# Delta stage: of every eight heads, the last one's key features move from VectorE to GpSimd

## The diff under test

GpSimd makes the key features of heads 7, 15, 23 and 31 of an item, four operations in 32; VectorE makes the other 28. GpSimd's copies of the job stand in fixed places of its step: after the memset, after `finish`, after `keep`, after `divide`. A new semaphore, `last_feat`, tells TensorE and ScalarE of them. The semaphore `stored` of another stage is now only made where that stage stores; nothing in the work of that stage differs.

```diff
+        def windows(t, i):
+
+            a = t[:, i, 0:F]
+            return bass.AP(a.tensor, a.offset, [a.ap[0], [1, 2], a.ap[1]])
+
+        def key_features(eng, item, V, i):
+
+            unit = 2 * V + i
+            t = y[(V // 4) % 2]["k"]
+            return eng.tensor_tensor(feat["k"][:, unit % RING, :, :], t[:, unit % HS, 2:2 + F].unsqueeze(1).broadcast_to([P, 2, F]),
+                                     windows(t, unit % HS), ALU.mult)
...
+            def last_key_features(item, part):
+
+                V = 4 * part + 3
+                head = UNITS * item + 2 * V
+                if begun(head - RING):
+                    pool.wait_ge(turned, count(head - RING, 1, 2))
+                pool.wait_ge(j_ready, count(item, NJ, J_USES.index(f"k{part}") + 1))
+                pool.nop(nofuse=True)
+                key_features(pool, item, V, 1).then_inc(last_feat, 1)
...
                     pool.memset(solved[u][:, :, :], 0.0).then_inc(cleared, 1)
+                if live(0):
+                    last_key_features(s, 0)
                 if live(3):
                     finish(s - 3)
+                if live(0):
+                    last_key_features(s, 1)
                 if live(1):
                     keep(s - 1, 0, 1 - u)
+                if live(0):
+                    last_key_features(s, 2)
                 if live(2):
                     divide(s - 2, 0)
+                if live(0):
+                    last_key_features(s, 3)
...
             def k_features(item, V, i):
 
-                unit = 2 * V + i
-                t = y[(V // 4) % 2]["k"]
-                dve.tensor_tensor(feat["k"][:, unit % RING, :, :], t[:, unit % HS, 2:2 + F].unsqueeze(1).broadcast_to([P, 2, F]),
-                                  windows(t, unit % HS), ALU.mult).then_inc(k_feat, 1)
+                key_features(dve, item, V, i).then_inc(k_feat, 1)
...
-                        if live(phase):
+                        if live(phase) and (2 * V + i + 1) % HS != 0:
                             k_features(item, V, i)
...
                     if begun(sub - 2):
-                        act.wait_ge(q_feat if name[0] == "q" else k_feat, count(sub - 2, HS))
+                        if name[0] == "q":
+                            act.wait_ge(q_feat, count(sub - 2, HS))
+                        else:
+                            act.wait_ge(k_feat, count(sub - 2, HS - 1))
+                            act.wait_ge(last_feat, count(sub - 2))
...
                     pe.wait_ge(q_feat, count(head))
-                    pe.wait_ge(k_feat, count(head))
+                    if (unit + 1) % HS == 0:
+                        pe.wait_ge(last_feat, (UNITS // HS) * item + unit // HS + 1)
+                    else:
+                        pe.wait_ge(k_feat, (UNITS - UNITS // HS) * item + (unit + 1 - unit // HS))
```

More of the change, by code:

```diff
@@ L575, in sign_projection @@
         ps_o = [bank(f"ps_o{u}") for u in range(2)]
-        ln_done, rstd_done, xt_turned, xt_ready, o_done, added, stored = (sem(n) for n in (
-            "ln_done", "rstd_done", "xt_turned", "xt_ready", "o_done", "added", "stored"))
+        ln_done, rstd_done, xt_turned, xt_ready, o_done, added = (sem(n) for n in (
+            "ln_done", "rstd_done", "xt_turned", "xt_ready", "o_done", "added"))
         loaded = [sem(f"loaded{u}") for u in range(2)] if load is not None else []
+        stored = sem("stored") if store is not None else None
         block = ctx.enter_context(nc.Block())
@@ L1008, in delta_attention @@
         ps_e = [bank(f"ps_e{u}") for u in range(2)]
-        (loaded, blank, stats_done, rstd_done, norm_saved, h_ready, h_redone, j_done, j_ready, q_feat, k_feat, kept, turned, copied,
+        (loaded, blank, stats_done, rstd_done, norm_saved, h_ready, h_redone, j_done, j_ready, q_feat, k_feat, last_feat, kept, turned, copied,
          g_done, gram_ready, qk_ready, lanes_in, lane_done, eps_ready, e_done, den_sum, den_ready,
          o_ready, stats2_done, rstd2_done, final, stored, cleared) = (sem(n) for n in (
-             "loaded", "blank", "stats_done", "rstd_done", "norm_saved", "h_ready", "h_redone", "j_done", "j_ready", "q_feat", "k_feat", "kept", "turned", "copied",
+             "loaded", "blank", "stats_done", "rstd_done", "norm_saved", "h_ready", "h_redone", "j_done", "j_ready", "q_feat", "k_feat", "last_feat", "kept", "turned", "copied",
              "g_done", "gram_ready", "qk_ready", "lanes_in", "lane_done", "eps_ready", "e_done",
@@ L1203, in stats_of @@
                     dve.bn_aggr(norm[w][:, j, 0:2], stats[:, j, :]).then_inc(stats_done, 1)
-            def windows(t, i):
-                a = t[:, i, 0:F]
-                return bass.AP(a.tensor, a.offset, [a.ap[0], [1, 2], a.ap[1]])
             def wait_for_features(item, V):
```

## The computation

```python
def _mul_roll_repeat(x):
    return jnp.concatenate([x * jnp.roll(x, i, axis=-1) for i in range(1, N_ROLL + 1)], axis=-1)   # N_ROLL = 2
...
qkvb = jnp.einsum('sbm,om->sbo', h, W_qkvb).reshape(slen, bsz, N_HEAD, 3 * D_HEAD + 1)
hq = qkvb[..., :D_HEAD]
hk = qkvb[..., D_HEAD:2 * D_HEAD]
...
hk = jnp.concatenate([jax.nn.relu(hk), jax.nn.relu(-hk)], axis=-1)
hq = jnp.concatenate([jax.nn.relu(hq), jax.nn.relu(-hq)], axis=-1)
hk = _mul_roll_repeat(hk)
hq = _mul_roll_repeat(hq)
hk = hk / hk.sum(-1, keepdims=True)
hq = hq / hq.sum(-1, keepdims=True)
...
def step(W, inp):
    q_t, k_t, v_t, b_t = inp
    v_old = jnp.einsum('bhd,bhdv->bhv', k_t, W)
    new_v = b_t * (v_t - v_old)
    W = W + jnp.einsum('bhd,bhv->bhdv', k_t, new_v)
    out_t = jnp.einsum('bhd,bhdv->bhv', q_t, W)
    return (W, out_t)
_, outs = lax.scan(step, W0, (qs, ks, vs, bs))
```

## Baseline

| | |
|---|---|
| median of 3 runs | 4221.97 us (4218.80 to 4223.07) |
| profiled execution | 4220.35 us, its span 4218.5 us |
| busy over the span | TensorE 3621.9 us (86%), VectorE 3108.4 (74%), ScalarE 2354.8 (56%), GpSimd 1715.1 (41%) |
| delta stage, about 1570 to 3520 us | VectorE busy 1794.7 of 1950 us, TensorE 1705.7, ScalarE 1228.9, GpSimd 485.8 |
| query features L1221, key features L1228 | 1024 each; 485 and 419 ns in the mean |

### Profiler output for the unedited kernel

How to read it: one execution, slowest core, us unless ns; L and a number is a source line. 1 busy time by engine, 2 the same in 40 slices (tenths; PEclk the granted TensorE clock), 3 DMA queues, 4 the chain that set the end, 5 groups by cost and what they waited for, 6 DMA issues and landing times. The chain is left out here.

```text
span 4218.5 us, 156547 instructions
## 1 busy us (share of the span) xinstructions
PE 3621.9 (86%) x55223; PEld 2598.4 (62%) x55223; DVE 3108.4 (74%) x11539; ACT 2354.8 (56%) x6928; POOL 1715.1 (41%) x2544
## 2 busy tenths in 40 slices
PE   5879999999999977898899889888898885677776
PEld 5646666666666655666666666666666664445454
DVE  5745555555555576999999999999999995555556
ACT  3546666666666555666666666666666652233332
POOL 3436666666666640222222222222222223333334
PEclk9979999999999999999999999999999997899889
DMA  3000000000000013222222221222212222000001
GB/s 106 0 0 1 1 0 0 0 0 0 0 0 0 1 38 61 46 43 43 43 38 46 43 45 35 46 43 43 44 37 47 43 44 54 1 0 0 0 0 41
DMA packets 354300, 108.90 MB, mean 26 GB/s; under 512 B 291640, under 2 KB 344400, under 8 KB 353744
## 3 DMA queue, kind: packets, MB, share of 16 engines
q1 hardware_dynamic: 351456, 100.17, 11.3%
q10 hardware_dynamic: 2288, 1.18, 0.1%
HBM read 54.09 MB, written 47.19 MB: 24 GB/s over the span
## 5 line engine op out<-in xcount | busy, mean ns | idle before, releaser
L720 POOL TENSOR_SCALAR soft_probs<-soft_probs,soft_inv 128x128 f32<-128x128 f32 (+1 forms) x1024 | 765.7, 765 | 381.8 <-DVE soft_inv L762 381.8
L1382 ACT COPY delta_featT<-delta_ps_f 128x512 f32<-128x512 f32 x1024 | 580.9, 618 | 404.9 <-PE delta_ps_f L1497 404.6
L818 ACT ACTIVATE soft_probs<-soft_probs,soft_neg_max 128x128 f32<-128x128 f32 (+1 forms) x1024 | 452.4, 444 | 341.4 <-DVE soft_neg_max L778 341.3
L756 DVE COPY soft_probsT<-soft_ps_t 128x768 f32<-128x768 f32 x256 | 245.1, 958 | 477.5 <-PE soft_ps_t L896 477.5
L1497 PE MATMUL delta_ps_f<-const_ident,delta_feat_k 128*128 128x128 f32 x2048 | 424.7, 289 | 129.3 <-DVE delta_feat_q L1221 64.2
L1221 DVE SCALAR_TENSOR_TENSOR delta_feat_q<-delta_y_q 128x256 f32<-128x256 f32 x1024 | 497.0, 485 | 24.7 <-ACT delta_y_k L1408 22.6
L1228 DVE TENSOR_TENSOR delta_feat_k<-delta_y_k 128x256 f32<-128x256 f32 x1024 | 429.2, 419 | 0.0
L1497 PE MATMUL delta_ps_f<-const_ident,delta_feat_q 128*128 128x128 f32 x2048 | 394.6, 275 | 0.2 <-issue 0.2
L1482 PE MATMUL delta_ps_j<-w_delta_qkvb,delta_hT 128*128 128x512 f32 x768 | 387.1, 612 | 0.5 <-ACT delta_hT L1399 0.5
L1320 DVE TENSOR_TENSOR delta_products<-delta_solved,delta_coeff 128x31 f32<-128x31 f32 (+15 forms) x992 | 374.4, 377 | 5.9
L1318 DVE TENSOR_TENSOR delta_solved<-delta_solved,delta_products 128x31 f32<-128x31 f32 (+15 forms) x992 | 355.0, 358 | 22.9 <-issue 14.4
(11 more groups left out here) (283 smaller groups left out, 8120.0 us busy)
## 6 DMA issues: line engine op xcount, KB each, us to landing
delta_lanes<-scratch_gram SPq DMA_DIRECT2D x64, 272.0 KB, 3.8
scratch_solved<-delta_solved SPq DMA_DIRECT2D x64, 256.0 KB, 3.3
delta_inverse<-scratch_solved SPq DMA_DIRECT2D x256, 64.0 KB, 2.3
scratch_gram<-delta_gram SPq DMA_DIRECT2D x128, 68.0 KB
scratch_gram<-delta_gram SPq DMA_DIRECT2D x256, 34.0 KB, 2.2
scratch_before<-residual SPq DMA_DIRECT2D x32, 128.0 KB, 1.8
scratch_after<-residual SPq DMA_DIRECT2D x256, 16.0 KB, 1.5
residual<-scratch_after SPq DMA_DIRECT2D x32, 128.0 KB, 2.1
```

Of the source, the lines that this page charges most:

```text
L720: pool.tensor_scalar(probs[w][:, i, cols], probs[w][:, i, cols], inv[w][:, i, j:j + 1], None, ALU.mult).then_inc(probs_ready, 1)
L818: mm = act.activation(probs[w][:, i, cols], probs[w][:, i, cols], ACT.Exp, scale=-1.0, bias=neg_max[w][:, i, j:j + 1], accum_out=sums[w][: ...
L1382: act.copy(featT[i][:, :, :].rearrange("p n (c s) -> p c n s", c=2)[:, :, :, 0:L], ps_f[i][:, :].rearrange("p (c n s) -> p c n s", c=2, s= ...
```

## Timing with the edit

The edit cost 0.84% of the run time.

The changed kernel takes 4257.05 us in the median of 4 runs (4255.66 to 4257.53), against 4221.80 us (4 runs): ratio 1.0084, 95% interval 1.0067 to 1.0101, 35 us slower. The profiled execution spans 4254.9 us. All runs counted are fast ones: one of the ten with the four key features left out was slow, 4487.90 us at a granted clock of 0.778 where the others have about 0.96, and is not counted.

The account below looks back on a forecast made before the run. The prediction took VectorE to bound the delta stage: 64 us put back by collisions less 42 us saved, net +22 us, gives 4243 us, within 4212 to 4264; chance of slower by over 0.2% 0.70.

Parts of the forecast that it names:

- VectorE bounds the stage: Delta stage: VectorE is the bounding engine, busy 565 of 600 us, against TensorE 534 and GpSimd 154.
- The collision: Delta stage: each new two-input GpSimd operation holds up a two-input VectorE operation about 0.50 us; 128 of them, 64 us.
- The saving: Delta stage: VectorE loses four key features an item at 0.33 us each, 1.3 us an item, 42 us over 32 items.
- the wait ahead of the DMA: VectorE's 1.34 us wait for the lanes: the key feature removed just ahead only lengthens it, coming out near even or dearer.
- GpSimd's order adds little: After GpSimd's layer norm: key features can be there when TensorE wants them, about a microsecond later; occasional TensorE waits.
- The rival: New operations fall into VectorE's idle time and one-input work, keeping most of 42 us: about 4185 us; faster, chance 0.17.

## Afterwards

### Why the prediction was right on the side, and where its sum was wrong

The main cause: GpSimd's key features stop VectorE's two-input operations, and what the move takes off VectorE gives nothing back. The same GpSimd operations added to the kernel before, with VectorE's own work unchanged and nobody waiting for the results, made it 44 us slower (4260.08 against 4216.12 us). With the four key features of an item left out and no GpSimd operation in their place, the kernel took 4212.89 against 4216.12 us.

- **VectorE bounds the stage: right.** With 16 of 32 key features an item made by nobody, the kernel took 4124.63 us instead of 4216.61.
- **The collision: right in kind, too large in size.** The prediction took 0.50 us for each of 128 operations, 64 us, from two collisions with GpSimd's layer norm (VectorE operations on 128x31 of 0.71 us instead of 0.21). Measured it is 44 us, 0.34 us each: in the trace three of an item's four operations stretch a VectorE operation by about 0.4 us (0.82 us instead of 0.41 on 128x255), and the first meets VectorE waiting for a DMA. When GpSimd wrote the tile by memsets without reading, that operation took 0.41 us again and the kernel 4216.83 us, the time of the kernel before.
- **The saving: this is the step that failed.** The prediction took 4 x 0.33 us an item, 42 us, as a gain. Leaving the four out gained 3 us by the medians and 1 us by the ratio of the runs, 0.9997, whose interval (0.9987 to 1.0007) includes no gain at all. The distance from start to start of an operation is what it occupies, not what the engine gains without it. Three of the four stood between two dependent operations of the triangular solve and filled the second one's wait (0.22 us gained, not 0.33); the fourth stood ahead of a wait for a DMA, which grew from 1.46 to 1.95 us an item (38.0 and 50.6 us over 26); and VectorE's stream got a new pause of 1.5 us a loop turn. The prediction saw the wait ahead of the DMA, but did not take its share out of the sum.
- **GpSimd's order adds little: right.** In the memset kernel TensorE and ScalarE wait for GpSimd as in the changed one, and it is no slower than the kernel before and some 4 us slower than the one in which nobody makes the four.
- **The sum, and the luck in it.** Forecast: 64 - 42 = +22 us, 4243 us. Measured: +35 us. A stall 20 us smaller and a saving 39 us smaller than forecast stand against each other, and only their difference shows in the total. That the total still came near is partly luck, and so is the side: the stall as measured with the saving as forecast would give 44 - 42 = +2 us, hardly a change. The move loses because its saving is missing, not because a stall of 0.34 us is dearer than an operation of 0.33 us.
- **What stays open.** The parts measured alone make 44 - 3 = +41 us, 6 us more than both together. In the traces, by the distance of the first from the last memset of `solved`, they make 37.3 - 7.0 = +30.3 us and the change +32.6, so the remainder there is small and of the other sign. The trace of the changed kernel has the same terms, as an estimate: +42 us (stalls, 1.31 us an item), -42 (operations gone), +13 (wait for the lanes: 46.4 us in 25 items against 38.0 in 26), +11 (waits laid bare, taken over from the kernel with the four left out) and +5 (pauses of issue), together +29 of 35.

The rival, that the new operations would fall into VectorE's idle time and one-input work, held for one of four.

### What to carry to other kernels

Before an operation is moved from VectorE to GpSimd, look in the trace at what VectorE does while GpSimd already reads two tiles: if its two-input operations end with GpSimd's, the moved work still costs VectorE, here 0.34 us for an operation that occupied it for 0.33 us. What an operation is worth on the engine that bounds is what the time does without it: one that stands between two dependent operations, or ahead of a wait for a transfer, may be worth little or nothing, so price it by leaving it out before pricing the move.

### What the runs showed that was not expected

- Leaving out 4 of 32 equal operations of the bounding engine gained 1 to 3 us (the interval includes zero), leaving out 16 gained 92 us: the gain is not in proportion to the number, and which ones go matters.
- VectorE's pause of issue at the loop's turn differs between the kernels: 14.4 us in five turns at one operation of the solve before the change, 12.6 us there and 7.5 us at the next product after it, with fewer instructions in the loop. With 16 key features left out, fewer still, there is none at that product. What causes it was not tried.
- Three memsets of 0.31 us in a row on GpSimd left VectorE's two-input operations at their 0.41 us; one multiply of 0.79 us doubled one of them.
- The hold-up was in the kernel before already, and larger. While GpSimd divides by the denominators there, one query-features operation takes 2.12 us instead of 0.41; beside GpSimd's copy, which has one input, an add of the solve on 128x192 takes 0.76 us instead of about 0.36. What it would bring to keep these jobs off VectorE's two-input work was not tried.

```profile
2425.14 0.88 POOL L1148 COPY delta_qk_kept<-delta_qk 128x512 f32<-128x512 f32 x1 [6.09 <-PE delta_ps_e L1546]
...
2433.94 1.95 POOL L1117 TENSOR_TENSOR delta_o<-delta_o,delta_den 128x1024 f32<-128x1024 f32 x1 [7.64 <-DVE delta_den L1249]
```

```profile
2425.49 0.76 DVE L1318 TENSOR_TENSOR delta_solved<-delta_solved,delta_products 128x192 f32<-128x192 f32 x1
...
2434.05 2.12 DVE L1221 SCALAR_TENSOR_TENSOR delta_feat_q<-delta_y_q 128x256 f32<-128x256 f32 x1
```
